# Two PSUM banks in turn for attention outputs, two instead of three for all other products, and a round's value products in one block: a decoder layer on one core

## The chip, the core and the metric

The kernel runs on 1 core of one Trainium2 chip. The metric is the device time of the whole launch in microseconds (us). Five engines work side by side and signal each other with semaphores: PE (TensorE, matmuls into PSUM), ACT (ScalarE), DVE (VectorE), POOL (GpSimd) and SP (SyncE, which issues the DMAs). PE works its instructions off in the order in which they are written, and so do the others; an instruction that waits holds up everything behind it on its engine.

## The reference

Three residual steps on x of shape (4, 256, 128), each followed by a layer norm; the second attention reads a context of 4 x 1601 rows:

```python
x = layernorm(x + self_attention(x))        # 16 heads of width 8, in chunks of 128, plus attention over chunk means
x = layernorm(x + cross_attention(x, ctx))  # 16 heads of width 8, 256 queries, 1601 keys per batch
x = layernorm(x + moe(x))                   # 8 experts of width 256, the best 2 of them, and one shared expert
# scores: softmax(q @ k.T / sqrt(8)) @ v ;  an expert: (silu(x @ w1) * (x @ w2)) @ w3
```

## The kernel before

The program is written engine by engine; what one engine's list holds is fixed by tables of jobs (`FRONT`, `SELF_JOBS`, `CROSS_JOBS`) that every engine walks through in the same order.

PSUM has eight banks. Banks 0 to 3 hold attention scores, two pairs in turn. Bank 4 (`O_BANK`) collects the attention outputs of one group. Banks 5 to 7 are a ring for all other products: projections of keys and values, transposes, output projections, router and experts. `ring_places` numbers these products in program order and gives product n the bank n modulo `NRING`. On PE, `claim(name)` waits until the product that held the same bank `NRING` places earlier has been copied out (`ring_emptied`); the engine that copies a product out, ACT or DVE, raises that semaphore.

*Self stage.* Nine ticks (`SELF_JOBS[0]` to `[8]`). In a tick PE writes the scores of two units (`self_scores`), then the value products of the two units before (`self_values`), then the tick's jobs. At the start PE also projects the values of the self attention in two halves (`project_v1`); the second half went through the ring.

*Cross stage.* 208 steps, 13 per group (`KT`), 16 groups (four heads of one batch each). A step is: PE scores (`cross_scores`, line 679), ACT exponent over 128 x 1024 (line 932), PE value products (`cross_values`, line 694). PE takes the steps in rounds of four: scores of m and m+1, the value products of the four steps before, scores of m+2 and m+3, then the round's jobs. Where a group ends inside the four steps (12 of the rounds), the value products are cut: those of the old group, then the jobs of m and m+1, then those of the new group, which wait until ACT has copied the old group's output out of bank 4 (`copy_cross_o`, line 941). ACT's list for a round is: the exponents of m and m+1, such a copy where there is one, the exponents of m+2 and m+3, the jobs.

*Experts.* For expert i of batch b, PE writes two products of 512 columns, each in two pieces (`hidden_piece`, line 723, called h(i,0) and h(i,1) here), and later one product of 256 columns in two pieces (`expert_piece`, line 734, called e(i)). ACT takes the tanh of h(i,0) (line 898), DVE multiplies it with h(i,0) (line 1274, which frees that bank) and then with h(i,1) (line 1280, which frees that one), and PE reads the result for e(i); DVE adds e(i) to the output (line 1296, two instructions). The order of claims is h(i,0), h(i,1), e(i-1), h(i+1,0), h(i+1,1), e(i) and so on. The steps behind 208 have no attention left: the tail holds the last experts of batch 2, the output work of batch 3 and all nine experts of batch 3.

Of the kernel before, what the change touches and what calls it, by code (L numbers as in the profile page):

```python
# [7 lines left out]
ALU = mybir.AluOpType  # L8
# [32 lines left out]
KP = 4  # L41
O_BANK, RING, NRING = 4, 5, 3
SHARED = E
EXPERTS = (SHARED,) + tuple(range(E))

FRONT = [("bound1", 0), ("bound1", 1), ("v1b",), ("keys", 0), ("gap1",)]
SELF_JOBS = {
# [93 lines left out]
def build(nc, x, xT, ctxT, w_self, w_cross, b_col, b_row, bv_col, w_moe, gate_w, consts, out):  # L141
    ctx = ExitStack()
    with ctx:
# [329 lines left out]
        def _(pe):  # L473
# [11 lines left out]
            def project_v1(c):  # L485
                into, full = claim(("v1b",)) if c else (O_BANK, v1_proj)
                for i in range(4):
                    t = 4 * c + i
                    last = pe.matmul(ps[:, into, i * D:(i + 1) * D], xsT[:, t * 128:(t + 1) * 128], wself[:, 2, :], start=True, stop=True)
                last.then_inc(full, 1)  # L490
# [33 lines left out]
            def means(c):  # L524
                pe.wait_ge(v1_ready, 1)
                until_copied(pe, ("v1b",))
                into, full = claim(("means", c))
                for i in range(4):
                    last = pe.matmul(ps[:, into, i * D:(i + 1) * D].rearrange("p (h d) -> p h d", h=H), c128, v1[:, 4 * c + i, :, 0:DH], start=True, stop=True)
                last.then_inc(full, 1)  # L530
# [45 lines left out]
            def self_values(u):  # L576
                b, g = divmod(u, G)
                pe.wait_ge(s1_exp, u + 1)
                if u % 2 == 0 and u:
                    pe.wait_ge(o_copied, u // 2)  # L580
                for c in range(CHUNKS):
                    for j in range(HG):
                        t, a = divmod(j, 2)
                        at = 512 * t + 256 * a + 128 * c
                        last = pe.matmul(ps[32 * j:32 * j + VW, O_BANK, u % 2 * S + c * 128:u % 2 * S + (c + 1) * 128], v1[:, CHUNKS * b + c, HG * g + j, :], probs[:, u % 4, at:at + 128], start=True, stop=True, tile_position=(0, 32 * j))  # L585
                last.then_inc(s1_av, 1)
# [95 lines left out]
            def cross_values(m):  # L682
                q, k = divmod(m, KT)
                b, g = divmod(q, G)
                if k == 0:
                    pe.wait_ge(o_copied, TICKS)
                    if q:
                        pe.wait_ge(o2_copied, q)
                if k == 0 and g == 0:
                    until_copied(pe, *[("values", n) for n in range(4 * b, 4 * b + 4)])  # L690
                    pe.wait_ge(v_ones, 3 if b else 2)
                pe.wait_ge(exp_done, m + 1)
                for j in range(HG):
                    last = pe.matmul(ps[32 * j:32 * j + VW, O_BANK, 0:S], vst[0:LK[k], b, k, HG * g + j, :], probs[0:LK[k], m % NP, j * S:(j + 1) * S], start=(k == 0), stop=(k == KT - 1), tile_position=(0, 32 * j))  # L694
                last.then_inc(av_done, 1)
# [48 lines left out]
            bound1(1)  # L744
            project_v1(1)
            keys(0)
            gap1()
            exact_maxima1()
            for w in range(TICKS + 1):
# [23 lines left out]
            for m in range(0, LAST, 4):  # L773
                scores_of(m, m + 1)
                behind = [v for v in range(m - 4, m) if 0 <= v < ALL]
                first_group = behind[0] // KT if behind else 0
                values_of([v for v in behind if v // KT == first_group])
                rest = [v for v in behind if v // KT != first_group]
                if rest:
                    jobs_of(m, m + 1)  # L780
                    values_of(rest)
                    scores_of(m + 2, m + 3)
                    jobs_of(m + 2, m + 3)
                else:
                    scores_of(m + 2, m + 3)
                    jobs_of(m, m + 1, m + 2, m + 3)


        @block.scalar
        def _(sc):  # L790
# [143 lines left out]
            def copy_cross_o(q):  # L934
                b, g = divmod(q, G)
                sc.wait_ge(av_done, KT * (q + 1))
                if g == 0:
                    until_filled(sc, (*before("turn_o", 2, b), 1))
                if q == 0:
                    sc.wait_ge(o_copied, TICKS)  # L940
                sc.activation(osb[:, b % 2, g, :], ps[:, O_BANK, 0:S], ACT.Copy).then_inc(o2_copied, 1)

# [14 lines left out]
        def _(ve):  # L957
# [79 lines left out]

            src, free = out_of(("v1b",))
            ve.tensor_tensor(v1[:, 4:8, :, 0:DH], tiles(ps[:, src, :], 4), bv, ALU.add).then_inc(free, 1)
            w = done(ve.tensor_reduce(ksum[:, :], kf1.rearrange("p (t n) -> p t n", t=NT), AX.X, ALU.add))  # L1040
# [63 lines left out]
            def copy_self_o(w):  # L1104
                b, gg = divmod(w, 2)
                ve.wait_ge(s1_av, 2 * w + 2)
                if gg == 0 and before("turn_o", 1, b):
                    until_filled(ve, (*before("turn_o", 1, b), 1))
                ve.tensor_copy(osb[:, b % 2, 2 * gg:2 * gg + 2, :], ps[:, O_BANK, :].rearrange("p (g n) -> p g n", g=2)).then_inc(o_copied, 1)

# [356 lines left out]
```

## Time and profile before

| | |
|---|---|
| runs before, median (lowest to highest) | 431.84 us (430.96 to 432.47), 3 runs |
| the profiled execution's own time | 429.53 us |
| its span in the trace | 427.7 us |
| busy: PE, ACT, DVE | 382.9 us (90%), 268.5 us (63%), 188.7 us (44%) |
| granted TensorE clock, mean | 0.99 |
| stretches: start, self stage, cross stage, tail | 0 to 17.8, 17.8 to 71.4, 71.4 to 374.2, 374.2 to 427.7 us |

The span runs from the first to the last instruction; 1.8 us lie around it. Busy time says little of the limit of a stage: PE's records overlap, and the ends of matmuls are modelled.

### The profile page before, as it was taken

The numbers are of one execution on the slowest core, as the hardware profiler recorded it, in microseconds if no ns is written. First come the engines' busy times: TensorE is split into PE (matmuls) and PEld (weight loads), VectorE is DVE, ScalarE is ACT, GpSimd is POOL, SyncE is SP. The second block draws the span as 40 slices with busy tenths as digits, with TensorE's granted clock in tenths as the row PEclk, the third lists the DMA queues.
The fourth block names the chain that finished last, engine by engine and source line by source line (L and its number), as shares of the span: only waits on it lengthen the run. The fifth ranks groups of instructions, "written<-read, shape, count | busy, mean of one in ns | idle before, by whom it ended". The sixth has DMA issues, their size and how long they took to land.

```text
span 427.7 us, 9995 instructions
## 1 busy us (share of the span) xinstructions
PE 382.9 (90%) x3950; PEld 265.4 (62%) x3950; DVE 188.7 (44%) x538; ACT 268.5 (63%) x341; POOL 94.5 (22%) x214
## 2 busy tenths in 40 slices
PE   5798797979997788899999999999899999989993
PEld 2686575555563454566677766657676666667792
DVE  2777667557876001041223324222232412257776
ACT  3774454666777777767777777877677787612220
POOL 8939526611230003000000303000030120012300
PEclk9999899999999999999999999999999999999997
DMA  7311753675664989555525534052324000000000
GB/s 245 99 59 59 111 121 89 91 179 176 186 97 99 111 151 130 139 85 84 89 45 73 78 51 77 14 74 48 52 41 62 2 14 2 2 0 2 12 2 12
DMA packets 22711, 32.76 MB, mean 77 GB/s; under 512 B 2712, under 2 KB 15960, under 8 KB 22616
## 3 DMA queue, kind: packets, MB, share of 16 engines
q1 hardware_dynamic: 22256, 31.91, 39.4%
q8 instruction: 32, 0.52, 0.5%
q10 hardware_dynamic: 408, 0.20, 0.3%
q14 instruction: 15, 0.12, 0.1%
HBM read 23.58 MB, written 5.44 MB: 68 GB/s over the span
## 4 chain that ended last, share of the span: by engine, by line
PE 71%; DVE 8%; issue 7%; ACT 7%; DMA 4%; SPq 1%; DVEq 0%; ACTq 0%
PE ps L694 22%; PE ps L679 18%; PE ps L723 12%; PE ps L734 6%; ACT probs L932 5%; DMA kst<-key_parts 3%; PE ps L573 3%; PE ps L521 2%; PE ps L477 1%; PE ps L585 1%; PE ps L513 1%; DVE mid L1274 1%; DMA xsT<-in_xT 1%; ACT mid L898 1%; SPq L366 1%
## 5 line engine op out<-in xcount | busy, mean ns | idle before, releaser
L932 ACT ACTIVATE probs<-ps 128x1024 f32<-128x1024 f32 (+1 forms) x208 | 200.9, 1025 | 75.2 <-PE ps L679 74.7
L679 PE MATMUL ps<-qst,kst 96*128 96x256 bf16 (+1 forms) x832 | 112.1, 274 | 12.0 <-ACT probs L932 10.4
L679 PEld LDWEIGHTS ps<-qst,kst 96*128 96x128 bf16 (+1 forms) x832 | 74.6, 99 | 54.0 <-ACT probs L932 29.6
L694 PE MATMUL ps<-probs,vst 128*9 128x256 f32 (+1 forms) x1664 | 101.8, 380 | 2.3 <-issue 2.1
L723 PE MATMUL ps<-xsT,late 128*128 128x256 f32 x288 | 73.0, 384 | 4.0 <-DVE mid L1274 2.7
L694 PEld LDWEIGHTS ps<-probs,vst 128*9 128x9 f32 (+1 forms) x1664 | 39.7, 90 | 46.6 <-issue 15.9
L313 POOL TENSOR_TENSOR root<-rstd 128x2 f32<-128x2 f32 x30 | 6.5, 218 | 248.5 <-DVE rstd L1139 239.8
L1274 DVE SCALAR_TENSOR_TENSOR mid<-mid,ps 128x512 f32<-128x512 f32 x36 | 24.8, 688 | 78.2 <-ACT mid L898 78.2
L723 PEld LDWEIGHTS ps<-xsT,late 128*128 128x128 f32 x288 | 50.1, 190 | 12.3 <-DVE mid L1274 3.6
L898 ACT ACTIVATE mid<-ps 128x512 f32<-128x512 f32 x36 | 21.6, 600 | 30.9 <-PE ps L723 30.9
L734 PE MATMUL ps<-late,mid 128*128 128x128 f32 x288 | 39.2, 277 | 1.4 <-DVE mid L1280 1.0
L734 PEld LDWEIGHTS ps<-late,mid 128*128 128x128 f32 x288 | 36.6, 191 | 5.0 <-DVE mid L1280 1.8
L1280 DVE SCALAR_TENSOR_TENSOR mid<-mid,ps 128x512 f32<-128x512 f32 x36 | 24.8, 688 | 28.9 <-PE ps L723 27.0
L1296 DVE SCALAR_TENSOR_TENSOR xs<-ps,gw,xs 128x128 f32<-128x128 f32 x64 | 19.4, 345 | 24.5 <-PE ps L734 24.2
L1341 POOL TENSOR_TENSOR late<-late 128x400 bf16<-128x400 f32 (+1 forms) x16 | 15.1, 941 | 44.4 <-DVE late L1071 38.2
L849 ACT ACTIVATE probs<-ps 128x1024 f32<-128x1024 f32 x16 | 15.6, 1021 | 10.4 <-PE ps L573 7.1
L573 PE MATMUL ps<-kst 64*128 64x128 f32 x256 | 17.7, 292 | 2.6 <-DVEq L1036 2.6
L1333 POOL TENSOR_SCALAR kst<-probs,cst 128x256 f32<-128x256 f32 x32 | 19.5, 623 | 1.2 <-ACT probs L798 1.1
L573 PEld LDWEIGHTS ps<-kst 64*128 64x128 f32 x256 | 16.1, 200 | 4.7 <-issue 4.5
L1375 POOL TENSOR_SCALAR xs<-xs,mv,rstd 128x128 f32<-128x128 f32 x20 | 16.2, 819 | 1.1
L513 PE MATMUL ps<-late,wcross 128*128 128x400 f32 (+1 forms) x32 | 13.9, 517 | 0.8 <-DVE late L1061 0.4
L521 PE MATMUL ps<-wcross,late 128*128 128x128 f32 (+1 forms) x104 | 14.6, 279 | 0.0
(155 smaller groups left out, 311.2 us busy)
## 6 DMA issues: line engine op xcount, KB each, us to landing
kst<-key_parts SPq DMA_DIRECT2D x144, 100.1 KB
key_parts<-late SPq DMA_DIRECT2D x12, 300.0 KB, 3.8
late<-in_w_moe SPq DMA_DIRECT2D x9, 384.0 KB, 17.3
late<-in_ctxT SPq DMA_DIRECT2D x4, 800.5 KB, 11.8
qst<-qparts SPq DMA_DIRECT2D x33, 64.0 KB
key_parts<-late SPq DMA_DIRECT2D x4, 300.8 KB, 4.0
kst<-kst SPq DMA_DIRECT2D x2, 300.4 KB
xsT<-in_xT SPq DMA_DIRECT2D x1, 512.0 KB, 3.8
```

The lines of the kernel that those rows point to most:

```text
L521: last = pe.matmul(ps[0:LK[t], into, i * D:(i + 1) * D], ctxs[:, b % 2, 128 * t:128 * t + LK[t]], wcross[:, 2, :], start=True, stop=True)
L573: last = pe.matmul(ps[:, 2 * (u % 2) + t, at:at + 128], km[64 * t:64 * t + 64, b % 2, 2 * g + a, c * 128:(c + 1) * 128], qm[64 * t:64 * t ...
L679: last = pe.matmul(ps[0:LK[k], 2 * (m % 2) + j // 2, (j % 2) * S:(j % 2 + 1) * S], kst[0:ROWS, s, j, 128 * k:128 * k + LK[k]], qst[0:ROWS, ...
L694: last = pe.matmul(ps[32 * j:32 * j + VW, O_BANK, 0:S], vst[0:LK[k], b, k, HG * g + j, :], probs[0:LK[k], m % NP, j * S:(j + 1) * S], star ...
L723: last = pe.matmul(ps[:, bank(name), f * S:(f + 1) * S], moe_w[:, e, a * F + f * 128:a * F + (f + 1) * 128], xsT[:, b * S:(b + 1) * S], st ...
L734: last = pe.matmul(ps[:, bank(name), piece * D:(piece + 1) * D], hidden[:, k % 2, f * S + piece * 128:f * S + (piece + 1) * 128], moe_w[:, ...
L898: sc.activation(gated[:, k % 2, :], ps[:, bank(("hidden", b, i, 0)), :], ACT.Tanh, scale=0.5).then_inc(tanh_done, 1)
L932: sc.activation(probs[0:LK[k], m % NP, :], ps[0:LK[k], 2 * (m % 2):2 * (m % 2) + 2, :].rearrange("p b n -> p (b n)"), ACT.Exp, scale=SCALE ...
L1274: ve.scalar_tensor_tensor(gated[:, k % 2, :], gated[:, k % 2, :], 1.0, ps[:, src, :], ALU.add, ALU.mult).then_inc(free, 1)
L1280: ve.scalar_tensor_tensor(hidden[:, k % 2, :], gated[:, k % 2, :], 0.5, ps[:, src, :], ALU.mult, ALU.mult).then_inc(free, 1)
L1296: last = ve.scalar_tensor_tensor(xs[:, t, :], ps[:, src, p * D:(p + 1) * D], gw[:, t, EXPERTS[i]:EXPERTS[i] + 1], xs[:, t, :], ALU.mult, A ...
L1333: last = po.tensor_scalar(km[:, b % 2, i, :], kf1[:, b * S:(b + 1) * S], blocks[:, i:i + 1], minus[:, i:i + 1], ALU.mult, ALU.add)
```

## The change

Bank 4 and bank 5 now take the attention outputs in turn (by group in the cross stage, by tick in the self stage), so that the value products of a new group need only the copy of the group before the last one. The ring shrinks to banks 6 and 7 (`NRING = 2`). A round's four value steps are issued as one block, and all of the round's jobs come behind the scores of m+2 and m+3. The second half of the self values is projected into bank 5, outside the ring, and issued behind `gap1`.

```diff
-O_BANK, RING, NRING = 4, 5, 3
+O_BANK, RING, NRING = 4, 6, 2
...
-FRONT = [("bound1", 0), ("bound1", 1), ("v1b",), ("keys", 0), ("gap1",)]
+FRONT = [("bound1", 0), ("bound1", 1), ("keys", 0), ("gap1",)]
...
             def project_v1(c):
-                into, full = claim(("v1b",)) if c else (O_BANK, v1_proj)
+                into, full = O_BANK + c, v1_proj
...
             def means(c):
-                pe.wait_ge(v1_ready, 1)
-                until_copied(pe, ("v1b",))
+                pe.wait_ge(v1_ready, 2)
...
-                if u % 2 == 0 and u:
-                    pe.wait_ge(o_copied, u // 2)
+                if u % 2 == 0 and u >= 4:
+                    pe.wait_ge(o_copied, u // 2 - 1)
...
                 if k == 0:
-                    pe.wait_ge(o_copied, TICKS)
-                    if q:
-                        pe.wait_ge(o2_copied, q)
+                    pe.wait_ge(o_copied, min(TICKS - 1 + q, TICKS))
+                    if q >= 2:
+                        pe.wait_ge(o2_copied, q - 1)
...
             project_v1(0)
             bound1(0)
             bound1(1)
-            project_v1(1)
             keys(0)
             gap1()
+            project_v1(1)
             exact_maxima1()
...
                 scores_of(m, m + 1)
                 behind = [v for v in range(m - 4, m) if 0 <= v < ALL]
-                first_group = behind[0] // KT if behind else 0
-                values_of([v for v in behind if v // KT == first_group])
-                rest = [v for v in behind if v // KT != first_group]
-                if rest:
-                    jobs_of(m, m + 1)
-                    values_of(rest)
-                    scores_of(m + 2, m + 3)
-                    jobs_of(m + 2, m + 3)
-                else:
-                    scores_of(m + 2, m + 3)
-                    jobs_of(m, m + 1, m + 2, m + 3)
+                values_of(behind)
+                scores_of(m + 2, m + 3)
+                jobs_of(m, m + 1, m + 2, m + 3)
...
-                sc.activation(osb[:, b % 2, g, :], ps[:, O_BANK, 0:S], ACT.Copy).then_inc(o2_copied, 1)
+                sc.activation(osb[:, b % 2, g, :], ps[:, O_BANK + q % 2, 0:S], ACT.Copy).then_inc(o2_copied, 1)
```

On PE, a round in which a group ends stands like this before (the round of steps 92 to 95; line 679 is scores, 694 value products, 734 e(2) and 723 h(4,0); the first row belongs to the round ahead):

```order
L723 MATMUL ps<-xsT,late 128x256 x4
L679 MATMUL ps<-qst,kst 128x256 x8
L694 MATMUL ps<-probs,vst 9x256 x12
L734 MATMUL ps<-late,mid 128x128 x4
L694 MATMUL ps<-probs,vst 9x256 x4
L679 MATMUL ps<-qst,kst 128x256 x8
L723 MATMUL ps<-xsT,late 128x256 x2
```

and like this now (the line numbers are one lower):

```order
L722 MATMUL ps<-xsT,late 128x256 x4
L678 MATMUL ps<-qst,kst 128x256 x8
L693 MATMUL ps<-probs,vst 9x256 x16
L678 MATMUL ps<-qst,kst 128x256 x8
L733 MATMUL ps<-late,mid 128x128 x4
L722 MATMUL ps<-xsT,late 128x256 x2
```

The 16 value products stand together, and e(2) has moved from between them to behind the second pair of scores.

In the tail the order of PE's instructions stays, but the semaphores of the claims differ. Before, for h(8,0), h(8,1) and e(7) of the last batch:

```order
L723 MATMUL ps<-xsT,late 128x256 [waits ring_emptied0]
L723 MATMUL ps<-xsT,late 128x256
L723 MATMUL ps<-xsT,late 128x256 [waits ring_emptied1]
L723 MATMUL ps<-xsT,late 128x256
L734 MATMUL ps<-late,mid 128x128 [waits ring_emptied2,ring_emptied1]
L734 MATMUL ps<-late,mid 128x128 x3
```

and now, for the same six rows:

```order
L722 MATMUL ps<-xsT,late 128x256 [waits ring_emptied1]
L722 MATMUL ps<-xsT,late 128x256
L722 MATMUL ps<-xsT,late 128x256 [waits ring_emptied0]
L722 MATMUL ps<-xsT,late 128x256
L733 MATMUL ps<-late,mid 128x128 [waits ring_emptied1]
L733 MATMUL ps<-late,mid 128x128 x3
```

e(7) used to claim bank 2 of the ring, which neither half of h(8) held; now it claims the bank that h(8,0) was written into four instructions earlier.

## Rows read from the trace of the kernel before

**Rows 1.** The page's chain that ended last: shares of the span by engine.

```profile
PE 71%; DVE 8%; issue 7%; ACT 7%; DMA 4%; SPq 1%; DVEq 0%; ACTq 0%
```

**Rows 2.** Stretches: length; busy us of PE, PEld, DVE, ACT, POOL; clock; DMA.

```profile
175.30:374.20 198.90, 194.14 (x2053) 131.23 (x2053) 56.62 (x176) 147.22 (x177) 15.98 (x56) 1.00 0.33 51
374.20:395.16 20.96, 17.91 (x112) 15.23 (x109) 13.47 (x46) 4.34 (x9) 3.99 (x14) 1.00 0.00 0
395.16:421.00 25.84, 24.31 (x146) 21.52 (x144) 18.93 (x49) 5.37 (x9) 3.99 (x14) 1.00 0.02 6
```

**Rows 3.** PE in order of time, steps 88 to 99: start, length, instructions, idle before.

```profile
198.78 1.04 PE L679 MATMUL ps<-qst,kst 96*128 96x256 bf16 x8
...
204.23 1.04 PE L679 MATMUL ps<-qst,kst 96*128 96x256 bf16 x8
...
210.89 0.61 PE L679 MATMUL ps<-qst,kst 96*128 96x256 bf16 x4 [0.29 <-ACT probs L932]
...
215.92 0.82 PE L679 MATMUL ps<-qst,kst 96*128 96x256 bf16 x6
```

**Rows 4.** One expert's cycle in the tail, all engines in order of time.

```profile
403.39 1.89 PE L723 MATMUL ps<-xsT,late 128*128 128x256 f32 x8
...
404.45 0.60 ACT L898 ACTIVATE mid<-ps 128x512 f32<-128x512 f32 x1 [2.02 <-PE ps L723]
...
405.12 1.05 PE L734 MATMUL ps<-late,mid 128*128 128x128 f32 x8
405.16 0.69 DVE L1274 SCALAR_TENSOR_TENSOR mid<-mid,ps 128x512 f32<-128x512 f32 x1 [0.64 <-ACT mid L898]
...
405.95 0.69 DVE L1280 SCALAR_TENSOR_TENSOR mid<-mid,ps 128x512 f32<-128x512 f32 x1
406.01 1.25 PE L723 MATMUL ps<-xsT,late 128*128 128x256 f32 x5
```

**Rows 5.** The tail's uneven places, in order of time.

```profile
381.26 0.42 DVE L1158 TENSOR_TENSOR xs<-ps,xs 128x256 f32<-128x256 f32 x1
...
383.11 0.69 DVE L1280 SCALAR_TENSOR_TENSOR mid<-mid,ps 128x512 f32<-128x512 f32 x1
...
383.86 1.99 PE L723 MATMUL ps<-xsT,late 128*128 128x256 f32 x8 [1.23 <-DVE mid L1280]
...
398.91 1.13 PE L723 MATMUL ps<-xsT,late 128*128 128x256 f32 x4 [0.96 <-DVE mid L1274]
```

**Rows 6.** Two rounds with output work among the experts (steps 112 and 164).

```profile
238.09 1.46 PE L723 MATMUL ps<-xsT,late 128*128 128x256 f32 x6
...
240.12 0.69 DVE L1274 SCALAR_TENSOR_TENSOR mid<-mid,ps 128x512 f32<-128x512 f32 x1
...
314.62 1.05 PE L734 MATMUL ps<-late,mid 128*128 128x128 f32 x8
...
316.24 0.69 DVE L1280 SCALAR_TENSOR_TENSOR mid<-mid,ps 128x512 f32<-128x512 f32 x1
```

**Rows 7.** Self stage, tick 4: the transpose of x, and DVE's copy of turn_o.

```profile
49.19 0.44 PE L621 MATMUL ps<-cst,xs 128*128 128x128 f32 x2 [3.19 <-DVE xs L1148]
...
50.58 0.29 DVE L1119 TENSOR_TENSOR on<-ps,rinv 128x128 f32<-128x128 f32 x1
```

**Rows 8.** Groups by line: ACT's second pass over a product of keys.

```profile
L843 ACT ACTIVATE late<-ps,bcol 128x400 bf16<-128x400 f32 (+1 forms) x6 | 3.5, 589 | 0.0
```

**Rows 9.** Cross stage, steps 20 to 23: the queries of batch 2 on PE.

```profile
109.32 0.59 PE L627 MATMUL ps<-xsT,wcross 128*128 128x256 f32 x2
```

**Rows 10.** The same steps: DVE's copy of values 11.

```profile
111.18 0.28 DVE L1082 COPY vst<-ps 65x128 f32<-65x128 f32 x1
```

**Rows 11.** Scores of the self stage after a wait on PE, all engines in order of time.

```profile
17.80 2.06 PE L573 MATMUL ps<-kst 64*128 64x128 f32 x32 [2.57 <-DVEq L1036]
...
49.56 3.31 PE L573 MATMUL ps<-kst 64*128 64x128 f32 x32
```

**Rows 12.** Busy time and granted clock behind the second of these waits.

```profile
49.50:53.00 3.50, 3.50 (x42) 3.17 (x44) 2.31 (x8) 1.50 (x3) 2.16 (x4) 0.59 0.96 107
```

More of the change, by code:

```diff
@@ L584, in self_values @@
                         at = 512 * t + 256 * a + 128 * c
-                        last = pe.matmul(ps[32 * j:32 * j + VW, O_BANK, u % 2 * S + c * 128:u % 2 * S + (c + 1) * 128], v1[:, CHUNKS * b + c, HG * g + j, :], probs[:, u % 4, at:at + 128], start=True, stop=True, tile_position=(0, 32 * j))
+                        last = pe.matmul(ps[32 * j:32 * j + VW, O_BANK + u // 2 % 2, u % 2 * S + c * 128:u % 2 * S + (c + 1) * 128], v1[:, CHUNKS * b + c, HG * g + j, :], probs[:, u % 4, at:at + 128], start=True, stop=True, tile_position=(0, 32 * j))
                 last.then_inc(s1_av, 1)
@@ L693, in cross_values @@
                 for j in range(HG):
-                    last = pe.matmul(ps[32 * j:32 * j + VW, O_BANK, 0:S], vst[0:LK[k], b, k, HG * g + j, :], probs[0:LK[k], m % NP, j * S:(j + 1) * S], start=(k == 0), stop=(k == KT - 1), tile_position=(0, 32 * j))
+                    last = pe.matmul(ps[32 * j:32 * j + VW, O_BANK + q % 2, 0:S], vst[0:LK[k], b, k, HG * g + j, :], probs[0:LK[k], m % NP, j * S:(j + 1) * S], start=(k == 0), stop=(k == KT - 1), tile_position=(0, 32 * j))
                 last.then_inc(av_done, 1)
@@ L1036, in _ @@
             ve.nop().then_inc(shift1_ready, 1)
-            src, free = out_of(("v1b",))
-            ve.tensor_tensor(v1[:, 4:8, :, 0:DH], tiles(ps[:, src, :], 4), bv, ALU.add).then_inc(free, 1)
+            ve.wait_ge(v1_proj, 2)
+            ve.tensor_tensor(v1[:, 4:8, :, 0:DH], tiles(ps[:, O_BANK + 1, :], 4), bv, ALU.add).then_inc(v1_ready, 1)
             w = done(ve.tensor_reduce(ksum[:, :], kf1.rearrange("p (t n) -> p t n", t=NT), AX.X, ALU.add))
@@ L1108, in copy_self_o @@
                     until_filled(ve, (*before("turn_o", 1, b), 1))
-                ve.tensor_copy(osb[:, b % 2, 2 * gg:2 * gg + 2, :], ps[:, O_BANK, :].rearrange("p (g n) -> p g n", g=2)).then_inc(o_copied, 1)
+                ve.tensor_copy(osb[:, b % 2, 2 * gg:2 * gg + 2, :], ps[:, O_BANK + w % 2, :].rearrange("p (g n) -> p g n", g=2)).then_inc(o_copied, 1)
             def turn_o_out(x, b):
```

## The prediction, made before the changed kernel had run

> **What bounds the kernel now.** I read the chain of waits first: PE holds 71% of it, no other engine more than 8% [rows 1]. Then the stretches [rows 2]. In the cross stage with experts PE is busy for 194.1 of 198.9 us and ACT for 147.2, in the second half of the tail PE for 24.3 of 25.8. So from 175 us on the time is PE's list, and whatever makes PE wait there is paid in full; whatever PE is spared is gained. In the first half of the tail PE idles for 3.0 us (20.96 - 17.91), and a new wait can partly fill such holes. Last I read rounds and cycles in order of time, to see what a claim on the ring finds: the bank of its predecessor free, or not yet.
>
> The change has two sides. It takes a wait and a cut out of the 12 rounds in which a group ends, and it takes a bank from every other product.
>
> **Gain: the rounds in which a group ends.** A plain round with four expert pieces runs from 198.78 to 204.23, 5.45 us. The next, with the cut, and the one behind it end at 215.92: 11.69 us for two, against 10.90 for two plain ones [rows 3]. The second of them starts its step 97 at 210.89, after a wait for an exponent: the scores behind the cut had come late, so ACT was late too. With one block of values both rounds should be plain, a gain of 0.79. Five boundaries among the experts have this pattern: 4.0 us. For the other seven I estimate from the same pattern: 0.7 for one with jobs only behind the cut, 1.2 for the one at step 68, 0.75 for two of the three at steps 16, 28 and 40 (at 28 a new claim eats it), 0.2 for the two at 120 and 172, where a router transpose makes three products in a round and a claim takes most of it back. Sum: 4.0 + 0.7 + 1.2 + 1.5 + 0.4 = **7.8 us less**. From below the gain is 0, if the cut cost nothing that PE doesn't pay elsewhere; from above 12 x 1.2 = 14.
>
> **Loss 1: the tail.** In a ring of two, e(i-1) takes the bank of h(i,0), and that is free only when ACT's tanh and DVE's first multiply are through. The cycle is in [rows 4]. Before: h to h, 406.01 - 403.39 = 2.62 us, and PE never stops; e starts at 405.12 while the multiply (405.16 + 0.69) is still running. Now: e starts behind that multiply, then h (0.89 later, 406.01 - 405.12), then tanh (1.06, 404.45 - 403.39), then the multiply (0.71, and 0.69 long), then e again, some 0.05 later: 3.40 us. The next h needs the bank of h(i,1), which the second multiply frees at 405.95 + 0.69, about as e ends, so it adds no wait. Each cycle is 0.78 longer. Seven cycles of batch 3 run so: 5.5 us.
>
> The start of batch 3 costs more. There PE now waits 0.96 us at h(1,1) for the multiply of h(0,0) [rows 5], which DVE does late, behind a norm. With two banks h(1,0) already waits for it, so one more product of 0.9 us and the tanh and multiply of h(1,0) follow the wait: about 2.0 us by laying the steps out. At the very end e(8) used to wait for its multiply anyway: 0.5 back.
>
> The first half of the tail mixes experts 4 to 8 of batch 2 with the output work of batch 3. Laid out claim by claim with the durations of [rows 4]: the second half of the head transpose waits for h(4,0), +0.5; h(5,0) waits for the addition of e(3), +0.6; the output projection waits for h(5,0), +1.25; e(4) waits for h(5,1), whose multiply stands in DVE's list behind the residual and the norm's start, 383.11 + 0.69 - 381.26 = 2.54 us after the projection [rows 5], +2.0 beyond PE's own work; of this 1.4 falls into the wait of 1.23 that PE has at 383.86 and a smaller one. That makes 2.95 at h(6,0). Then e(5) and e(6) 0.78 each, h(8,0) 0.9, h(8,1) 1.2, less 1.05 of old waits: 5.6 in all.
>
> Tail: 5.6 + 2.0 + 5.5 - 0.5 = **12.6 us more**. From below only the seven cycles, 5.5; from above every one of 14 experts and the places named without credit for old waits, 16.
>
> **Loss 2: three products in one round of the cross stage.** With two products a round the claims find their banks free, because a round of scores and values lies between. With a third the first one's bank is wanted in the same round. At step 112, h(7,1) claims the bank of h(7,0) at 238.53 (238.09 + one piece of 0.44) and gets it at 240.81, behind ACT's exponents and DVE's norm: 2.3. At step 164, e(5) comes at 314.62 and its bank is free at 316.93: 2.3 [rows 6]. At step 176 the router's small DVE work stands ahead instead; between the 0.69 of a multiply and 2.3 I take 1.5. At 104, 108, 156 and 160 the copy is a multiply or an addition of 0.6 to 0.7 that PE reaches partly late: 2.2 for the four. Sum: **8.3 us more**, between 5 and 10.
>
> **Loss 3: the early cross stage.** The queries of batch 2 start at 109.32 [rows 9] and would take the bank of values 11, which DVE copies only at 111.18 + 0.28 [rows 10], behind a chain of key work: **2.2 us more**. Later claims in that stretch I count at nothing, since DVE then catches up; from above one more microsecond.
>
> **Loss 4: the self stage.** In tick 4 the transpose of x (49.19) takes the bank of the first half of the head transpose, which DVE frees at 50.58 + 0.29 [rows 7], behind its norm: 1.7. In tick 6 the second half of a head transpose takes the bank of a product of keys that ACT reads in two passes of 0.59 [rows 8], 1.1 after PE gets there. In tick 0 the chunk means follow each other through one bank, 0.6. Like places in ticks 2, 5 and 8 fall into waits that follow anyway. **3.4 us more**, between 1.7 and 5. Moving the second half of the self values behind `gap1` I cost at nothing: it fills the 2.57 us in which PE waits for the first scores [rows 11]; without that cover it would cost about 1.05, what eight like records of e take [rows 4].
>
> **Sum.** -7.8 + 12.6 + 8.3 + 2.2 + 3.4 = 18.7. From the profiled execution's 429.53 that gives 448.2; the median of the runs shown lies 2.3 above it (431.84), which gives 450.5. I forecast 450, slower by about 4%.
>
> **A rule weighed.** PE idled for 3.19 us [rows 7], and the 32 score records behind it took 3.31 us where they take 2.06 [rows 11]; over that stretch the granted clock averaged 0.59 [rows 12], mostly the lower level, 1.2 GHz, in place of 2.4. A wait of 2.57 us was followed by 2.06, the full clock [rows 11]. My layout has waits of 0.8 in the tail's cycles and of at most 2.3 elsewhere, so I add nothing. The Trainium skill, "TensorE: Matmul & The Clock Gate", section "A second HAM failure mode: psum-queue depth-cycling", tells of a kernel that cycled through PSUM banks and idled briefly between groups of matmuls, and whose clock then went to and fro between its two levels; by it the tail would cost more than my sum.
>
> **Rivals.** *The clock falls (12%).* Each fall costs about 3.31 - 2.06 = 1.25 us of work; four to eight of them in the tail and at the long waits add 5 to 10: 455 to 460. For it: the new cycle has a hole in every 3.4 us. Against it: the wait of 2.57 did no harm.
>
> *The tail fills its old holes (18%).* If the waits of the first half fall mostly into the 3.0 us that PE idles there, and only the seven cycles count in full, the tail costs some 6 and not 12.6, and the total is 443. For it: that half is already bound by dependencies. Against it: the projection and e(4) wait one behind the other.
>
> *The second output bank gains nothing (6%).* The sum is then 26.5: 458. It would need rounds with a cut to be as long as plain ones once the rest moves, against 11.69 and 10.90. The Trainium skill, the same page, section "HAM oscillation — how this bites in real kernels", reports a kernel to which PSUM double-buffering gave no further gain; the trace speaks against that here.
>
> *Not slower (5%).* One mechanism could do it: the cut starves ACT for longer than one pair of rounds shows. To pay for 26.5 us, each of the 12 boundaries would have to give 2.2 us, nearly three times 0.79; above that the kernel is faster, for instance 427 at 2.4. Nothing in the rows of a boundary is that long.
>
> The forecast itself holds 59%, with its own range 446 to 454. The range that leaves 2 in 10 out reaches to the rivals above and below, 440 to 457. A difference of 0.3% (1.3 us) is about what a measurement of this kernel can tell from none: faster 0.03, same 0.02, slower 0.95.
>
> **What would show it.** In the profile after: e(i) on PE waits for DVE's first multiply in each late cycle, and h to h takes 3.4; the last matmul lies some 12.6 further behind the end of the cross stage; PE waits for DVE of about 2 us at steps 112 and 164; boundary rounds are as long as plain ones; the transpose of x starts about 1.7 later against its tick; the granted clock stays full in the tail. I am wrong if the tail's cycles stay near 2.62, that is if a claim doesn't hold PE as the program order says, or if boundary rounds gain far more than 0.79.

## The result and the profile after

| | before | after |
|---|---|---|
| median (lowest to highest) | 432.15 us (430.96 to 433.92), 4 runs | 460.43 us (459.81 to 463.99), 4 runs |
| ratio, 95% interval | | 1.0686 (1.0643 to 1.0728) |
| profiled execution, span | 429.53, 427.7 us | 459.81, 458.0 us |
| granted TensorE clock, mean of that execution | 0.990 | 0.969 |

The change makes the kernel 28.3 us slower. The forecast was 450, in a range of 440 to 457: the sign and most of the places are right, and the time lies above the range. In the ratios of this document executions far above the fastest of their kernel are left out, so a ratio can differ a little from that of two medians.

On the page after, the chain that ended last is still PE's. The line of the granted clock, in 40 slices and in tenths, has three 7s and an 8 ahead of its last slice, where the kernel before has a single 8:

```profile
PEclk9999799799999999999998999999999999979998
...
PE 72%; DVE 11%; ACT 6%; issue 6%; POOL 2%; DMA 1%; DVEq 0%; SPq 0%; ACTq 0%
```

The stretches that answer to [rows 2], with the same columns (stretch, length, busy time of PE, PEld, DVE, ACT, POOL, clock, DMA):

```profile
183.26:388.60 205.34, 194.04 (x2053) 133.36 (x2053) 56.96 (x176) 147.99 (x177) 16.08 (x56) 0.99 0.31 52
388.60:417.54 28.94, 21.54 (x112) 17.06 (x109) 13.79 (x44) 4.34 (x9) 4.01 (x14) 0.88 0.00 0
417.54:451.30 33.76, 26.80 (x146) 20.36 (x144) 19.87 (x50) 5.38 (x9) 4.01 (x14) 1.00 0.02 5
```

Each stretch holds as many matmuls as its counterpart before (2053, 112 and 146). In the first, PE is busy for as long as before, 194.0 us, and the stretch is 6.4 us longer: PE waits 11.3 us where it waited 4.8. The first half of the tail has grown from 20.96 to 28.94 us and ran at a clock of 0.88; the second from 25.84 to 33.76, with PE idle for 7.0 us of it (33.76 - 26.80) where it had 1.5.

(In the lines of after, 572 are the self scores, 596 the head transposes, 613 the output projection, 620 the transposes of x, 626 the queries, 678 and 693 the scores and values, 722 h, 733 e, 889 tanh, 1265 and 1271 the two multiplies, 1073 the copy of values, 1110 the copy of turn_o.) Boundary rounds, which answer to [rows 3]; columns: start, length, engine, line, instructions:

```profile
205.97 1.04 PE L678 MATMUL ps<-qst,kst 96*128 96x256 bf16 x8
...
211.41 1.04 PE L678 MATMUL ps<-qst,kst 96*128 96x256 bf16 x8
...
216.87 1.04 PE L678 MATMUL ps<-qst,kst 96*128 96x256 bf16 x8
...
222.33 1.04 PE L678 MATMUL ps<-qst,kst 96*128 96x256 bf16 x8
```

Three rounds of 5.44, 5.46 and 5.46 us: the two that took 11.69 before take 10.92. A cycle of the tail, which answers to [rows 4]:

```profile
424.22 1.13 PE L733 MATMUL ps<-late,mid 128*128 128x128 f32 x8 [0.71 <-DVE mid L1265]
...
425.19 1.89 PE L722 MATMUL ps<-xsT,late 128*128 128x256 f32 x8
...
426.25 0.60 ACT L889 ACTIVATE mid<-ps 128x512 f32<-128x512 f32 x1 [2.97 <-PE ps L722]
426.95 0.69 DVE L1265 SCALAR_TENSOR_TENSOR mid<-mid,ps 128x512 f32<-128x512 f32 x1 [1.14 <-ACT mid L889]
...
427.79 1.13 PE L733 MATMUL ps<-late,mid 128*128 128x128 f32 x8 [0.71 <-DVE mid L1265]
```

e to e is 3.57 us. e waits for the first multiply, as laid out; two of the legs are a little longer than in the sum, the first and the last: e to h 0.97 (0.89), h to tanh 1.06 (1.06), tanh to multiply 0.70 (0.71), the multiply 0.69, its end to e 0.15 (0.05).

The waits that the losses 1 to 4 named (answering to [rows 5] to [rows 10]), each with the idle time of PE and what ended it:

```profile
52.45 0.66 PE L620 MATMUL ps<-cst,xs 128*128 128x128 f32 x2 [4.21 <-DVE on L1110]
...
118.29 0.67 PE L626 MATMUL ps<-xsT,wcross 128*128 128x256 f32 x2 [1.70 <-DVE vst L1073]
...
248.65 1.61 PE L722 MATMUL ps<-xsT,late 128*128 128x256 f32 x4 [2.17 <-DVE mid L1265]
...
328.75 1.13 PE L733 MATMUL ps<-late,mid 128*128 128x128 f32 x8 [2.29 <-DVE mid L1271]
...
397.18 0.68 PE L613 MATMUL ps<-wcross,onT 128*128 128x128 f32 x4 [1.15 <-DVE mid L1265]
...
400.59 2.05 PE L733 MATMUL ps<-late,mid 128*128 128x128 f32 x8 [2.29 <-DVE mid L1271]
```

The first is the transpose of x in tick 4, with a wait of 4.21 where it had 3.19 [rows 7]. The others are steps 112 (2.17, forecast 2.3) and 164 (2.29, forecast 2.3), the queries of batch 2 (1.70, forecast 2.2), and in the tail the projection (1.15, forecast 1.25) and e(4) (2.29). What the forecast did not have stands in the stretches around them; the clock is the third column from the end:

```profile
51.00:58.20 7.20, 5.75 (x66) 4.80 (x66) 2.25 (x8) 2.43 (x3) 2.92 (x5) 0.53 0.80 94
...
81.80:88.80 7.00, 6.47 (x45) 3.19 (x46) 1.73 (x9) 2.41 (x4) 2.39 (x13) 0.51 0.70 95
...
249.10:252.70 3.60, 3.60 (x24) 2.07 (x26) 0.69 (x1) 1.55 (x2) 2.83 (x11) 0.53 0.10 23
...
399.30:406.30 7.00, 5.71 (x18) 4.64 (x19) 2.58 (x9) 0.60 (x1) 4.01 (x14) 0.51 0.00 0
406.30:453.90 47.60, 35.49 (x198) 27.54 (x197) 28.43 (x84) 7.16 (x13) 4.01 (x14) 1.00 0.01 4
```

While PE works there are four stretches at the lower level, 1.2 GHz, where the kernel before has one [rows 12]. (Both have one more behind PE's last matmul, from 422.4 us before and from 454.0 after, where it slows nothing but counts in the mean.) Matmuls in them take nearly twice their time, for instance in the second and the fourth:

```profile
85.19 3.60 PE L693 MATMUL ps<-probs,vst 128*9 128x256 f32 x32
...
402.43 3.62 PE L722 MATMUL ps<-xsT,late 128*128 128x256 f32 x8
```

The same 32 value records take 1.91 at the full clock, the same eight of h 1.89. Set beside like rows at the full clock, PE's work is about 8.3 us longer in the four stretches than it would have been (0.7 over what tick 4 lost before, 3.1, 1.7 and 2.8). This is an estimate from the rows.

### The profile page after: what moved, and what is told of

It reads as the page before. It is cut to its first block, busy times and chain, and to the rows that moved or that the text cites. A ratio compares the mean times of both kernels' runs of the same rounds, so it can differ in the third digit from the quotient of the medians.

```text
span 458.0 us, 9992 instructions
## 1 busy us (share of the span) xinstructions
PE 394.2 (86%) x3950; PEld 270.7 (59%) x3950; DVE 189.9 (41%) x538; ACT 269.7 (59%) x341; POOL 94.3 (21%) x214
## 3 DMA queue, kind: packets, MB, share of 16 engines
HBM read 23.58 MB, written 5.44 MB: 63 GB/s over the span
## 4 chain that ended last, share of the span: by engine, by line
PE 72%; DVE 11%; ACT 6%; issue 6%; POOL 2%; DMA 1%; DVEq 0%; SPq 0%; ACTq 0%
PE ps L693 21%; PE ps L678 19%; PE ps L722 12%; PE ps L733 8%; PE ps L572 3%; ACT probs L923 3%; PE ps L521 2%; DVE mid L1265 2%; POOL kst L1324 2%; ACT mid L889 2%; PE ps L584 1%; PE ps L513 1%; DVE xs L1287 1%; PE ps L613 1%; DMA xsT<-in_xT 1%
## 5 line engine op out<-in xcount | busy, mean ns | idle before, releaser
L678 PEld LDWEIGHTS ps<-qst,kst 96*128 96x128 bf16 (+1 forms) x832 | 76.8, 100 | 48.5 <-ACT probs L923 28.4
L722 PE MATMUL ps<-xsT,late 128*128 128x256 f32 x288 | 75.7, 396 | 7.4 <-DVE mid L1265 4.3
L693 PEld LDWEIGHTS ps<-probs,vst 128*9 128x9 f32 (+1 forms) x1664 | 40.9, 91 | 45.5 <-issue 12.3
L733 PE MATMUL ps<-late,mid 128*128 128x128 f32 x288 | 40.6, 284 | 13.2 <-DVE mid L1271 6.7
L840 ACT ACTIVATE probs<-ps 128x1024 f32<-128x1024 f32 x16 | 15.6, 1022 | 11.9 <-PE ps L572 11.9
## 6 DMA issues: line engine op xcount, KB each, us to landing
late<-in_w_moe SPq DMA_DIRECT2D x9, 384.0 KB, 16.1
```

Source lines behind the costliest of these rows:

```text
L678: last = pe.matmul(ps[0:LK[k], 2 * (m % 2) + j // 2, (j % 2) * S:(j % 2 + 1) * S], kst[0:ROWS, s, j, 128 * k:128 * k + LK[k]], qst[0:ROWS, ...
L693: last = pe.matmul(ps[32 * j:32 * j + VW, O_BANK + q % 2, 0:S], vst[0:LK[k], b, k, HG * g + j, :], probs[0:LK[k], m % NP, j * S:(j + 1) * ...
L722: last = pe.matmul(ps[:, bank(name), f * S:(f + 1) * S], moe_w[:, e, a * F + f * 128:a * F + (f + 1) * 128], xsT[:, b * S:(b + 1) * S], st ...
L733: last = pe.matmul(ps[:, bank(name), piece * D:(piece + 1) * D], hidden[:, k % 2, f * S + piece * 128:f * S + (piece + 1) * 128], moe_w[:, ...
```

## The experiments

The question: is the excess of some 10 us over the sum of 18.7 the clock, or are terms of the sum too small? And is each term what its mechanism says? The times below are medians over all executions of a run; the kernel before, run beside them, took 433.41, 432.14 and 432.02 in the three sessions (experiments 1 to 4, 5 to 7, 8 and 9).

**1. One output bank and the cut rounds, the ring stays at two** (undoes the gain alone; the edit is shown against the kernel after).

```diff
-                    pe.wait_ge(o_copied, min(TICKS - 1 + q, TICKS))
-                    if q >= 2:
-                        pe.wait_ge(o2_copied, q - 1)
+                    pe.wait_ge(o_copied, TICKS)
+                    if q:
+                        pe.wait_ge(o2_copied, q)
```

Beside these lines the loop over the rounds is that of the kernel before, with its cut, and the self stage has one output bank.

> The changed kernel with one part of the change undone: one bank for the outputs again, and the rounds in which a group ends cut in two again; the ring stays at two. By the sum of the prediction the second output bank and the uncut rounds are worth 7.8 us, and the trace after shows the distance to the kernel before fall by about 0.8 us at each pair of such rounds in the cross stage, so this kernel should take about 468 us (460.4 + 7.8), 465 to 470. The rival, that the second output bank gains nothing because the cut only moved the wait, gives 460 to 462.

470.0 us (467.9 to 477.4); ratio to before 1.0896 (1.0770 to 1.1023). PE in order of time, the rounds of the fence above:

```profile
211.31 1.04 PE L678 MATMUL ps<-qst,kst 96*128 96x256 bf16 x8
...
216.75 1.04 PE L678 MATMUL ps<-qst,kst 96*128 96x256 bf16 x8
...
223.41 0.61 PE L678 MATMUL ps<-qst,kst 96*128 96x256 bf16 x4 [0.29 <-ACT probs L931]
...
228.44 1.04 PE L678 MATMUL ps<-qst,kst 96*128 96x256 bf16 x8
```

The plain round takes 5.44 us, the two behind it 11.69 again (228.44 - 216.75), with the wait for the exponent. The profiled spans lie 8.1 us apart (466.1 and 458.0), at mean clocks of 0.970 and 0.969. The second output bank and the uncut rounds, undone here together, are worth about what was forecast: 8.1 by the spans and 9.6 by the medians, against 7.8. The rival that they gain nothing is out.

**2. Six banks in the tail.** The products of steps 208 and later claim banks 6, 7 and 0 to 3 in turn.

```diff
-O_BANK, RING, NRING = 4, 6, 2
+O_BANK, RING = 4, (6, 7, 0, 1, 2, 3)
+NRING = len(RING)
+STAGES = ((0, 1), (0, 1), (0, 1, 2, 3, 4, 5))
```

`STAGES` lists the entries of `RING` that the self stage, the cross stage and the tail use.

> The changed kernel with one part altered: the products of the tail (steps 208 and later, when the four score banks are free) claim six banks in turn, the two of the ring and the four of the scores; all stages ahead of it keep the ring of two. If the loss in the tail is the claim of a product on the bank of the product but one before it, it goes: the trace after is 14.9 us behind the kernel before at the start of the tail and 30.4 us at its end, so 460.4 - 15.5 = about 445 us, 443 to 448, and the tail's seven cycles fall from 3.57 us to 2.62 or less. By the prediction's own terms alone (12.6) it would be 448. The rival, that VectorE's chain of a cycle sets the tail whatever the banks, gives 457 to 460 and cycles that stay near 3.5.

442.6 us (440.3 to 451.3); ratio 1.0225 (1.0104 to 1.0345). PE in the tail, and the tail's window:

```profile
416.44 1.05 PE L737 MATMUL ps<-late,mid 128*128 128x128 f32 x8
...
419.06 1.05 PE L737 MATMUL ps<-late,mid 128*128 128x128 f32 x8
```

```profile
388.90:432.20 43.30, 40.26 (x261) 35.49 (x250) 30.17 (x89) 9.72 (x18) 8.03 (x28) 1.00 0.01 4
```

e to e is 2.62, PE's own work; the clock is full throughout the tail. By the medians 17.8 us come back, by the spans 16.3 (458.0 and 441.7), a little more than expected, from a change that touches only which bank a product of the tail claims; the tail's slow stretch, about 2.8 us, went with it. More than three banks bring the cycle no further: 2.62 is what the kernel before has.

**3. Three ring banks in the self stage**, one for the outputs there; bank 5 goes to the outputs at the first group that needs it.

```diff
-O_BANK, RING, NRING = 4, 6, 2
+O_BANK, RING = 4, (5, 6, 7)
...
+STAGES = ((0, 1, 2), (1, 2), (1, 2))
...
-FRONT = [("bound1", 0), ("bound1", 1), ("keys", 0), ("gap1",)]
+FRONT = [("bound1", 0), ("bound1", 1), ("v1b",), ("keys", 0), ("gap1",)]
...
+                    if q == 1:
+                        until_copied(pe, *SELF_NAMES)
```

> The changed kernel with one part altered: through the self stage the ring has three banks and the outputs one, and the second value projection goes through the ring, as in the kernel before; from the cross stage on bank 5 is handed to the outputs and the ring has two. Theory: the ring of two costs the self stage 3.4 us by the prediction's loss 4, and by the trace after 6.2 us at the first step of the cross stage, the fall of the clock in tick 4 among it; so 460.4 - 3.4 = 457 by the sum and 454 by the trace, 452 to 457. The rival, that the transfer that step 13 waits for (the kernel before waits for it too) takes most of this, gives 459 to 460.

458.0 us (455.6 to 459.6); ratio 1.0599 (1.0497 to 1.0702): between the two theories, and neither is confirmed by the time alone. The trace shows why. The first scores of the cross stage start at 71.42, as in the kernel before (71.40), and not at 77.59: the self stage got all of its 6.2 us back. But then PE waits for the keys of step 13, as the kernel before does (1.59 us), and the clock is at its lower level in seven stretches of 3 to 7 us in place of four. Two of those that the kernel after does not have:

```profile
90.22 0.61 PE L684 MATMUL ps<-qst,kst 96*128 96x256 bf16 x4 [2.12 <-DMA kst<-key_parts]
...
112.61 1.19 PE L632 MATMUL ps<-xsT,wcross 128*128 128x256 f32 x2 [1.70 <-DVE vst L1082]
```

```profile
91.50:95.40 3.90, 3.90 (x35) 2.07 (x28) 0.00 (x0) 1.32 (x3) 0.00 (x0) 0.56 0.64 136
112.00:119.20 7.20, 6.59 (x44) 3.11 (x45) 4.65 (x11) 2.77 (x4) 1.82 (x3) 0.53 0.83 219
```

The wait of 1.70 us at the queries of batch 2 is the one of the kernel after, to the hundredth; there the clock stayed full behind it, here it was at the lower level for most of the 7.2 us around and behind it.

**4. Work for PE in the waits.** Matmuls that nobody reads, at five places ahead of the four slow stretches.

```diff
+            def filler(to, times, cols=512):
+                for _ in range(times):
+                    pe.matmul(ps[:, to, 0:cols], wself[:, 0, :], wself[:, :, :].rearrange("p w d -> p (w d)")[:, 0:cols], start=True, stop=True)
...
             def turn_x(b):
+                if b == 0:
+                    pe.wait_ge(s1_exp, 9)
+                    filler(0, 3)
```

> The changed kernel with matrix multiplications added that nobody reads, at five places where TensorE waits in the trace after ahead of a stretch at a granted clock of 0.5: three of 512 columns ahead of the first transpose of x (tick 4), one of 256 and one of 512 in the first round of the cross stage, two of 512 ahead of the second half of the shared expert's hidden product at step 112, one and two of 512 ahead of the out projection and the fifth expert's output of batch 2 in the tail. If the falls of the clock cost path time, the four stretches at 0.5 (two of 6.83, one of 3.41, and 6.83 in the tail) go or shrink, and the time falls by 5 to 6 us to about 455, 453 to 457. The rival, that the slower matrix multiplications were hidden behind other waits or that the clock falls all the same, gives 460 to 462, with the added work on top.

455.5 us (453.7 to 458.4); ratio 1.0546 (1.0447 to 1.0645): 5 us less, with work added. Three of its four executions had a mean clock of 0.988 to 0.991; the four of the kernel after had 0.963 to 0.970. The four executions all lie below the four of the kernel after. In the profiled one, the slowest of the four, the four old stretches are at the full clock (two are shown), and four others are not, at about 112, 146, 327 and 413 us (the first is shown):

```profile
51.00:58.20 7.20, 5.25 (x78) 4.38 (x78) 3.67 (x12) 3.43 (x6) 2.95 (x5) 1.00 0.81 103
81.80:88.80 7.00, 7.00 (x86) 4.44 (x78) 4.14 (x11) 4.72 (x6) 4.66 (x15) 1.00 0.57 78
111.60:118.80 7.20, 6.40 (x43) 2.99 (x44) 4.84 (x11) 2.77 (x4) 2.00 (x3) 0.53 0.66 194
```

Where PE was kept busy the clock stayed full, and the time was what the clock theory said. But the clock fell elsewhere in that execution, so the filling took away places, not the cause.

**5. The kernel before with two banks in the tail alone.**

```diff
-O_BANK, RING, NRING = 4, 5, 3
+O_BANK, RING = 4, (5, 6, 7)
+STAGES = ((0, 1, 2), (0, 1, 2), (1, 2))
```

> The kernel before with one thing altered: in the tail (steps 208 and later) its products claim two banks in turn instead of three; everything ahead is as before. If the tail's loss is the ring of two by itself, the time rises by the 12.6 us of the prediction's loss 1, to about 445 us, or by the 15.5 us that the trace after lost there, to 448; 443 to 449, with tail cycles of about 3.57 us where there were 2.62. The rival, that the changed kernel's tail is slow because its work arrives there in another state (clock, a late batch), leaves it at 432 to 436.

448.1 us (443.9 to 454.3). e to e in the tail:

```profile
417.11 1.13 PE L738 MATMUL ps<-late,mid 128*128 128x128 f32 x8 [0.61 <-DVE mid L1278]
...
420.68 1.13 PE L738 MATMUL ps<-late,mid 128*128 128x128 f32 x8 [0.61 <-DVE mid L1278]
```

```profile
385.20:392.30 7.10, 6.19 (x20) 5.12 (x21) 2.75 (x6) 0.60 (x1) 4.01 (x14) 0.52 0.00 0
```

3.57 us, as in the kernel after. Up to the tail this kernel ran level with the one before; its profiled span is 16.1 us longer (443.8 and 427.7), and a stretch at half clock, some 3 us of slower matmuls, is among them. Loss 1 is the ring's alone, about 13 at a full clock against the forecast 12.6.

**6. Both repairs: three banks in the self stage, six in the tail** (2 and 3 together).

> The changed kernel with both alterations of the earlier runs: three ring banks in the self stage (bank 5 lent to the outputs from the cross stage on) and six banks in turn in the tail; in the cross stage two output banks and a ring of two. If the earlier gains add up as measured (17.8 us for the tail, 2.5 us for the self stage), 440 us. If the self stage is worth the 6 us or more that its trace was ahead at step 14 of the cross stage, and what was given back after it was the accident of where the clock fell, 434 to 437. A rival by which both alterations draw on the same wait gives 443.

441.1 us (435.8 to 443.8); ratio 1.0207 (1.0143 to 1.0272). The median is that of the first theory, the fastest execution that of the second: three executions at a mean clock of 0.980 took 435.8 to 439.3, three at 0.968 to 0.972 took 442.9 to 443.8. Inconclusive as a test of the self stage; time and mean clock go together here.

**7. The idle output bank lent to third products** (on top of 6). In a round in which no group ends, one output bank is idle; the third product of such a round takes it.

```diff
+                    if i == 2 and m >= 8 and m not in copying:
+                        q = (m - 4) // KT
+                        give(name, 0 if q % 2 == 0 else 7)
+                        LENT[name] = q
...
+                if LENT.get(name):
+                    pe.wait_ge(o2_copied, LENT[name])
...
+                    until_copied(pe, *[name for name in LENT if LENT[name] == q - 1])
```

> As the kernel with three banks in the self stage and six in the tail, and in the cross stage the output bank that no group uses is lent to the third product of a round: eleven products, among them those of steps 20, 112, 164 and 176, none in a round in which a group ends. By the terms of loss 2 (112: 2.3, 164: 2.3, 176: 1.5, and of the four others those at 108 and 160, about 1.1) and by loss 3 (2.2) it should be up to 9 us faster than that kernel: 426 to 431 us, which is below the kernel before. The rival, that the wait of the third product only becomes a wait for VectorE's chain of the hidden product, leaves it within 2 us of that kernel.

428.1 us (422.8 to 438.8, 12 executions); ratio 0.9858 (0.9813 to 0.9903): 1.4% faster than the kernel before, and 13 us faster than the kernel of 6 by the medians, 10.0 by the profiled spans (424.0 and 434.0). h(7,1) at step 112 and e(5) at step 164 follow without a wait:

```profile
238.54 1.46 PE L752 MATMUL ps<-xsT,late 128*128 128x256 f32 x6
...
314.15 1.05 PE L763 MATMUL ps<-late,mid 128*128 128x128 f32 x8
```

So the two waits of 2.17 and 2.29 us are the ring's claims too. The clock in tick 4 of this kernel's profiled execution:

```profile
50.32 0.44 PE L646 MATMUL ps<-cst,xs 128*128 128x128 f32 x2 [3.20 <-DVE xs L1169]
```

```profile
50.00:54.00 4.00, 3.68 (x68) 3.15 (x69) 3.14 (x11) 2.32 (x3) 2.03 (x3) 1.00 0.98 116
```

```profile
76.40:79.70 3.30, 3.30 (x31) 1.43 (x33) 1.53 (x9) 1.94 (x2) 1.11 (x6) 0.53 0.93 136
```

In the first window, behind a wait of 3.20 us, the clock stays full; the kernel before has 3.19 at the same place [rows 7] and 0.59 behind it [rows 12]. In the second window, the first round of the cross stage, it is at the lower level, where the kernel before has it full.

**8. The same with filling** in tick 4, in the first round of the cross stage, ahead of the output projection there and ahead of the last transpose of x.

```diff
+                if b == 0:
+                    pe.wait_ge(s1_exp, 9)
+                    filler(0, 3)
+                if b == 3:
+                    pe.wait_ge(o2_copied, 2)
+                    filler(5, 2)
```

> The kernel that lends the idle output bank, with matrix multiplications added that nobody reads: three of 512 columns ahead of the first transpose of x (tick 4), one of 256 in the first round of the cross stage and one of 256 ahead of the out projection there, two of 512 ahead of the last transpose of x in step 30's round. The twelve executions of the kernel without them spread from 422.8 us at a mean clock of 0.992 to 438.8 us at 0.963. If the clock's falls are what spreads them, and they follow TensorE's waits at these places, the executions come out at a clock of 0.985 or more and at 422 to 426 us. The rival, that falls come where they come and not behind these waits, leaves the median at 427 to 431 us and the spread as wide.

425.3 us (424.2 to 428.9, 5 executions); ratio 0.9883 (0.9828 to 0.9939), clocks 0.984 to 0.993. The median is where the clock theory put it, but two of the five lie above its 422 to 426, one of them (428.9) at a clock of 0.989. The spread is narrower than that of 7, in five executions against twelve. The two ratios overlap, so that the filling helps is not shown by them.

**9. The kernel before with the filling of tick 4 alone.**

> The kernel before with one thing added: three matrix multiplications of 512 columns that nobody reads ahead of the first transpose of x (tick 4), where TensorE waits 3.19 us and the granted clock then shows 0.5 for 3.41 us. If that stretch costs path time it goes, and the time falls by about 1.5 us, to 430 to 431 us, at a clock of 0.99; if the products of tick 4 were hidden behind other waits, the time stays at 432. A rival by which the fall comes later instead, in the cross stage where TensorE is busier, gives 432 to 434.

431.7 us (428.6 to 437.7, 11 executions); ratio 0.9970 (0.9928 to 1.0011): no difference. The profiled execution:

```profile
49.60 0.44 PE L628 MATMUL ps<-cst,xs 128*128 128x128 f32 x2 [0.62 <-DVE xs L1155]
```

```profile
49.50:53.00 3.50, 3.40 (x67) 2.89 (x67) 2.72 (x9) 2.20 (x3) 1.75 (x3) 1.00 1.02 121
75.10:78.80 3.70, 3.70 (x32) 1.92 (x34) 1.74 (x9) 1.94 (x2) 1.00 (x6) 0.54 0.89 128
```

The slow stretch of tick 4 is gone, and one stands at the first round of the cross stage instead: the rival by which it comes later. The trace shows what each is worth. The first scores of the cross stage start at 69.99, 1.41 us earlier than before (71.40), and behind the new slow stretch, at step 8, PE is 0.20 us later than before (82.16 and 81.96). One more slow stretch lies at 171 to 175. My expectation of 430 to 431 missed.

## Why the prediction was wrong

**The step that failed is "so I add nothing".** From one wait of 3.19 us with a slow stretch behind it and one of 2.57 without, I took it that waits of at most 2.3 us leave the clock alone. Experiment 3 shows a wait of 1.70 with a slow stretch, experiment 7 one of 3.20 without: the length of a wait, by which I decided, does not tell them apart. My own loss 4, moreover, made the very wait longer that had the slow stretch, and it grew to 4.21. The kernel after spends four stretches at the lower level; 1 minus the clock, times the length, makes 11.9 us in them (3.4 + 3.4 + 1.7 + 3.4), against 1.4 in the kernel before [rows 12]. Not all of that lies on the path, since PE also waits in these stretches. What it costs I take from the kernel before by itself: its 38 executions with a known clock, in the three sessions, run from 428.5 us at 0.991 to 439.0 at 0.970, and a straight line through them falls by 3.8 us for each 0.01 (by 3.4 without the two that the ratios leave out). The executions of after lie 0.015 lower on average (0.968 and 0.983): **about 6 us**. That is an estimate from that line, and a rough one: within one session the slope is 2.9 to 5.0, which makes 4 to 8 us, and 0.968 lies just below the clocks that the line was drawn through. Experiment 4 got 5 back by keeping PE busy. Without these 6 us the time would have been some 454 us, inside the range. The rival "the clock falls", 12%, is nearest to what came: it counted four to eight falls at 1.25 us each, in the tail and at the long waits, and gave 455 to 460. There were four, of 0.7 to 3.1 us, and with the terms below they made 460; but the argument for it, the hole in every cycle of the tail, is not what brought them. The sign that I had named, a full clock in the tail, failed at 399.30.

The Trainium skill's page "TensorE: Matmul & The Clock Gate", section "A second HAM failure mode: psum-queue depth-cycling", tells of a clock that goes to and fro in a kernel that cycles through PSUM banks with brief idle times between groups of matmuls. I took it to bear on the tail's cycles, and there the trace disagrees: from 406.30 to 453.90, which holds all of them, the clock is 1.00. The one slow stretch of the tail lies ahead of the cycles, among its uneven places.

**The rest of the sum.** The two traces, set side by side, show where the time went. PE's first scores of the cross stage and its first matmul of the tail, before:

```profile
71.40 1.04 PE L679 MATMUL ps<-qst,kst 96*128 96x256 bf16 x8
...
89.64 0.61 PE L679 MATMUL ps<-qst,kst 96*128 96x256 bf16 x4 [1.59 <-DMA kst<-key_parts]
...
374.19 1.13 PE L723 MATMUL ps<-xsT,late 128*128 128x256 f32 x4
```

and after:

```profile
77.59 1.04 PE L678 MATMUL ps<-qst,kst 96*128 96x256 bf16 x8
...
388.59 1.13 PE L722 MATMUL ps<-xsT,late 128*128 128x256 f32 x4
```

PE is 6.2 us late at the first place, 14.4 at the second, and the span is 30.3 longer. That is 6.2, 8.2 and 15.9 for the self stage, the cross stage and the tail, where the sum had 3.4, 2.7 (8.3 + 2.2 - 7.8) and 12.6: 11.6 over it. (By the medians it is 9.6; the profiled execution before lies 2.6 us below its median.) Of the 11.6 the slower matmuls make 8.3, as above, and the wait of 1.59 for the keys, which PE no longer meets as it comes later, takes 1.6 back. The other 4.9 are terms that were too small: about 2.1 in the self stage, 2.3 in the cross stage and 0.5 in the tail. By terms:

- *Gain, 7.8.* Right: two rounds at 10.92, and 8.1 us between the profiled spans when experiment 1 undoes it.
- *Loss 1, 12.6.* Right in its mechanism, and nearly in its size: 15.9 less 2.8 for the clock is 13.1. The cycle was forecast at 3.40 and is 3.57, seven times 0.17, 1.2 us, from small hand-overs of 0.1 that the layout left out; other places in the tail cost a little less than their terms. Experiment 2 gave the whole tail back, experiment 5 put it into the kernel before.
- *Loss 2, 8.3, and loss 3, 2.2.* The waits are 2.17, 2.29 and 1.70 where 2.3, 2.3 and 2.2 were forecast. Experiment 7 removed them, 10.0 us by the spans where up to 9 were expected, but with fewer slow stretches. Later claims of the early cross stage, which I counted at nothing, cost 1.0 between steps 24 and 36 (9.05 and 10.06 us late).
- *Loss 4, 3.4.* The start of the cross stage is 6.2 us late. Experiment 3 gave all of that back, by three banks and the old place of the second value projection together. Of it the slower clock of tick 4 is 0.7 (the score records take 3.79 where they took 3.31 [rows 11], the values behind them 1.65 for 1.39). The rest, some 5.4, lies above the term's upper end of 5. The first scores start at 18.27 where they started at 17.80, in place of nothing for the moved value projection, and tick 0 costs 0.9 in place of 0.6.
- No experiment isolates the 2.3 us of the cross stage.

The other rivals: the second output bank gains (6% went to its gaining nothing); the first half of the tail did not swallow its waits; nothing made the kernel less slow than the sum. The Trainium skill, the same page, section "HAM oscillation — how this bites in real kernels", was cited with a kernel to which double-buffering in PSUM gave no further gain; this kernel's traces differ, with 8.1 us between the spans of experiment 1 and of the kernel after.

## What to carry to other kernels

A bank taken from a ring costs wherever a product claims the bank of the one before the last and that bank has not been copied out yet, and these costs can be summed from the trace before; but on a path that is PE's, new waits can also bring stretches at a lower clock, which the sum must carry as a term with a chance, not as nothing. Price it, roughly, by how the kernel's own executions spread with their mean clock, and do not infer from one or two waits which length is harmless. And banks need not belong to one use for the whole kernel: giving them by stage, and lending an idle one, kept the gain of the second output bank without its price (428.1 us against 432.1 before and 460.4 after).

## What the runs showed of the hardware

The same wait does not always have the same effect on the granted clock: 1.70 us at the queries of batch 2 left it at its upper level in one kernel and stood beside 7.2 us at 0.53 in another; 3.19 and 3.20 us at the transpose of x did and did not bring the lower level. With a wait filled, the slow stretch came later (75.10 in place of about 50), and the mean clock over eleven executions of that kernel, 0.975 to 0.993, is not above that of the kernel before, 0.970 to 0.992. What decides when the clock falls behind a wait stays open here.

One kernel's time follows its mean clock, though not exactly: twelve executions of the kernel of experiment 7 run from 422.8 us at 0.992 over 428.3 at 0.978 to 438.8 at 0.963, but a second one at 0.978 took 434.7.
